# Expert stage of a two-layer kernel: attended pairs are turned one step earlier on SyncE's queue, and GpSimd's two jobs of a step change places

## The chip, the cores and the metric

The kernel runs on one core of a Trainium2 chip. The metric is device time in microseconds (us): the time of one execution. Lower is better. About 0.2% (3.5 us here) is what a measurement of this kernel can tell from no change.

## The reference

Two layers, each of the form `x = x + s * silu(f)`, over 4 x 2048 tokens of width 256. What matters here is layer 0:

```
xn = layernorm(x)
s  = linear attention of xn, 16 heads of 16:
     q, k = elu(.) + 1;  kv = sum_n k v;  z = 1 / (q . sum_n k + 1e-6)
     out  = (q kv z) @ w_out.T + b_out
g  = mixture of 16 experts, 2 of them for each token:
     h = silu(x W1 + b1) * (x W3 + b3);  h = [sqrt(|h|^2 + 1), h]
     o = h W2 + b2;                      o = [sqrt(|o|^2 + 1), o]
     (plus one shared expert, and a normalised sum over the chosen experts)
```

Layer 1 (retention and a feed-forward net with four-bit weights) is not touched by the change.

## The kernel before, in words

The program is a chain of phases with a barrier of all engines between them. The change lies in `phase_experts` alone, which runs from about 368 to 679 us of the profiled execution. It does two jobs side by side.

**Experts.** Tokens were gathered into slots by expert, 144 tiles of 128 rows. A step takes two such tiles, so there are 72 steps (`count`). For step n: SyncE turns the rows of two steps at once by a DMA transpose (`turn_rows`, L1465, even steps only); TensorE projects (`project`, L242 with `experts_gT`, closed by the bias matmul of L1554); ScalarE takes a tanh (`gate`, L1625); VectorE multiplies (`hidden`, L1714 and L1718), squares (`square`, L1697) and clamps the sum (`hidden_clamp`, L1704); GpSimd raises it to the power a half (`times`, L1514: one instruction for the root of step n's hidden rows and of step n-5's output rows), called **the root** below; ScalarE rounds to 16 bits (`hidden_hi`, L1630); VectorE takes the rest (`hidden_lo`, L1723); SyncE turns the hidden rows (`turn_hidden`, L1472); TensorE projects down (`down`, L242 with `experts_hT`, closed by L1565); ScalarE copies and squares the outputs (`output`, L1637 and L1639); VectorE clamps (`out_clamp`, L1709); SyncE stores both (`store`, L1478), which waits for the root that belongs to its rows (L1477).

**Attention outputs.** The 64 token tiles go in 32 pairs p, one in every two steps: TensorE `queries` (L1578), ScalarE `negative` (L1607, L1609), VectorE `query` (L1667), ScalarE `query_hi` (L1614), VectorE `query_lo` (L1673), TensorE `numerators` (L1593), VectorE `divide` (L1678, L1680, four of L1686), ScalarE `attended_hi` (L1620: upper halves into `o16`), GpSimd `attended_lo` (L1500: o minus the upper halves into the lower halves of `o16`), called **the lower half** below, and SyncE `turn_attended` (L1485: a DMA transpose of `o16` into `xT_all`), called **the turn** below.

Each engine runs its own list in order. On TensorE, ScalarE and VectorE it is a table of (skew, count, stage): in its step c an engine does stage k for tile c minus the skew, in the order of the table. ScalarE's order within a step is output (skew 7), hidden_hi (3), gate (1), query_hi (3), attended_hi (8), negative (1); VectorE's is out_clamp (7), square and hidden_clamp (2), query (2), hidden_lo (3), hidden (1), query_lo (3), divide (6). SyncE's list has turn_hidden (7), turn_rows (0), store (11), turn_attended (14). GpSimd runs a plain loop over n.

Four waits matter. ScalarE's `attended_hi` of pair p waits until the turn of pair p-2 has landed, as `o16` has two places (`act.wait_ge(s_oT[p.slot], slot_free(p))`, L1619). ScalarE's `hidden_hi` of step n waits for the root of step n (`s_time`, L1628). GpSimd's lower half waits for `attended_hi` (`s_ohi`, L1499), and its root waits for both clamps of VectorE (`s_te`, `s_teo`). TensorE's `numerators` of pair p wait for `divide` of pair p-1 (`s_o`, L1587), since they share one place in the accumulators.

TensorE reads twelve steps' expert numbers into registers at once (`pe.load`, in `experts`), ahead of a `down`.

Of the kernel before, what the change touches and what calls it, by code (L numbers as in the profile page):

```python
# [104 lines left out]
def done(t):  # L105
    return t.n + (LAG + 1)
# [63 lines left out]
def unrolled(count, stages, slots=LAG):  # L170

    depth = max(skew for skew, _ in stages)
    for s in range(count + depth):
        for skew, stage in stages:
            if 0 <= s - skew < count:
                stage(Tile(s - skew, (s - skew) % LAG, (s - skew) // LAG, (s - skew) % slots))
# [51 lines left out]
def prime(eng, *sems):  # L228
    for s in sems:
        eng.sem_inc(s, LAG)  # L230


def through(eng, passed):

    eng.sem_inc(passed, 1)
# [1177 lines left out]
def phase_experts(nc, ps, E16, B16, ones2, power, tile_expert, slots_dram, rows_dram, late, kv_sum, kvm16, blocks, heads,  # L1413
# [4 lines left out]
    count = SLOT_TILES // U  # L1418
    OLAG = 5
    N = U * P  # L1420
    with Phase(nc, "experts") as ph:
# [33 lines left out]
        @block.sync  # L1455
        def _(sp):
            by_pair = rows_dram.rearrange("(t k p) d -> t p k d", k=U, p=P)
            slots = slots_dram.rearrange("(t r) d -> t r d", r=2 * U * P)

            def turn_rows(t):  # L1460

                if t.n % 2 == 0:
                    if t.n >= 6:
                        sp.wait_ge(s_up, t.n - 5 + LAG + 1)
                    sp.dma_start_transpose(gT[:, t.pair % 3].rearrange("p c k m -> p c (k m)"), slots[t.pair]  # L1465
                                           ).then_inc(s_gT[t.pair % 3], 16)

            def turn_hidden(t):
                sp.wait_ge(s_hlo, done(t))
                if t.n >= 4:  # L1470
                    sp.wait_ge(s_down, t.n - 4 + LAG + 1)
                sp.dma_start_transpose(hT[:, t.n % 4].rearrange("p a k m -> p (a k) m"),  # L1472
                                       hs16[:, t.n % 4].rearrange("p a k m -> p (a k m)")).then_inc(s_hT[t.n % 4], 16)

            def store(t):
                sp.wait_ge(s_oc, done(t))
                sp.wait_ge(s_time, t.n + OLAG + LAG + 1)  # L1477
                sp.dma_start(by_pair[t.n], os[t.n % 4]).then_inc(s_store[t.n % 4], 16)  # L1478

            def turn_attended(t):  # L1480
                p = t.n // 2
                if t.n < TILES and t.n % 2 == 0:
                    sp.wait_ge(s_ohi, p + LAG + 1)
                    sp.wait_ge(s_olo, p + LAG + 1)
                    sp.dma_start_transpose(xT_all[:, t.n:t.n + U].rearrange("p k c m -> p (k c) m"),  # L1485
                                           o16[:, p % LAG].rearrange("p k a d -> p (k a d)")).then_inc(s_oT[p % LAG], 16)
            unrolled(count, [(7, turn_hidden), (0, turn_rows), (11, store), (14, turn_attended)])
            for u in range(4):
                sp.wait_ge(s_store[u], 16 * (count // 4))
            for u in range(LAG):  # L1490
                sp.wait_ge(s_oT[u], 16 * (TILES // U // LAG))

        @block.gpsimd
        def _(pool):
            prime(pool, s_time, s_olo)
            pool.wait_ge(s_one, 1)

            def attended_lo(p):
                pool.wait_ge(s_ohi, p + LAG + 1)  # L1499
                pool.tensor_tensor(o16[:, p % LAG, :, 1], o[:, p % LAG], o16[:, p % LAG, :, 0], ALU.subtract).then_inc(s_olo, 1)  # L1500

            def times(n):

                u, o = n % LAG, n - OLAG
                if n < count:
                    pool.wait_ge(s_te, n + LAG + 1)
                    if n >= 4:
                        pool.wait_ge(s_hlo, n - 4 + LAG + 1)
                if o >= 0:
                    pool.wait_ge(s_teo, o + LAG + 1)  # L1510
                    pool.wait_ge(s_store[o % 4], 16 * (o // 4))
                through(pool, s_pass)
                which = slice(0 if n < count else 1, 2)
                pool.tensor_tensor(rows[:, n % 4, which, :, 0], se[:, u, which], power[:, which], ALU.pow).then_inc(s_time, 1)  # L1514

            for n in range(count + OLAG):
                if n % 2 == 0 and 0 <= n - 6 < TILES:
                    attended_lo((n - 6) // 2)
                times(n)

        @block.tensor
        def _(pe):
# [1143 lines left out]
```

## Time and profile before

| | us |
|---|---|
| device time, median of 3 executions | 1747.19 (1745.15 to 1748.41) |
| device time of the profiled execution | 1746.23 |
| span of the profiled execution, first to last instruction | 1744.4 |
| TensorE busy | 1357.3 (78%) |
| VectorE busy | 1399.7 (80%) |
| ScalarE busy | 1220.6 (70%) |
| GpSimd busy | 1171.9 (67%) |

The phases run one behind another, so a stage's time is read from its own stretch. The expert stage in full flow goes from the first lower half (394.04 us) to the last (659.26 us): 31 periods of one pair each. In the views, PE is TensorE's matmuls, PEld its weight loads, DVE is VectorE, ACT ScalarE, POOL GpSimd, and SPq SyncE's queue. A row of the timeline gives start, duration, engine, line, operation, the names it writes and reads, and in brackets how long the engine had been idle before it and what ended that.

### The profile page before, as it was taken

Reading aid. Unit: us, or ns where it says so; the run is one execution under the profiler, and the core shown is the slowest. Engines: PE = TensorE matmul, PEld = TensorE weight load, DVE = VectorE, ACT = ScalarE, POOL = GpSimd, SP = SyncE. Lnnn points to the kernel's source line nnn. Section 1 sums busy time; section 2 is a strip of 40 time slices with the busy share of each in tenths; the row PEclk is TensorE's granted clock in tenths of the full one; section 3 lists DMA queues with packets and bytes.
Section 4 is the critical chain, followed back from the end, with each engine's and each line's share of the span. In section 5 each row is a group of like instructions: output and inputs, shape, how many; then the busy total and the mean of one; then the engine's idle time right before and its main releaser. Section 6 shows DMA issues by size and latency. Waiting matters only on the chain. (4 is left out here: it accounts for less than half of the span.)

```text
span 1744.4 us, 63801 instructions
## 1 busy us (share of the span) xinstructions
PE 1357.3 (78%) x21833; PEld 957.1 (55%) x21834; DVE 1399.7 (80%) x3774; ACT 1220.6 (70%) x3356; POOL 1171.9 (67%) x1293
## 2 busy tenths in 40 slices
PE   3539999979888985146526999999987899999857
PEld 2515555557666763124313666666664566666646
DVE  7878888868777764898858999999984688888748
ACT  7817888857777764657657888888754677777645
POOL 6838888733333435777416999999874677877747
PEclk9999999989999997575768999999999999999969
DMA  8726778879888786667634666556552122222238
GB/s 256 236 87 179 208 208 205 204 153 182 178 187 185 185 181 172 210 222 231 211 102 100 126 125 131 124 122 133 108 113 59 45 54 53 51 53 54 49 102 292
DMA packets 495357, 256.27 MB, mean 147 GB/s; under 512 B 359357, under 2 KB 484864, under 8 KB 494720
## 3 DMA queue, kind: packets, MB, share of 16 engines
q1 hardware_dynamic: 482658, 219.11, 52.5%
q0 software_dynamic: 12576, 35.67, 6.3%
q8 instruction: 60, 0.98, 0.2%
q14 instruction: 63, 0.52, 0.1%
HBM read 79.52 MB, written 73.44 MB: 88 GB/s over the span
## 5 line engine op out<-in xcount | busy, mean ns | idle before, releaser
L242 PE MATMUL ps<-all_late,l_xq_T 128*128 128x352 f16 x1536 | 252.0, 316 | 62.5 <-DMA l_xq_T<-l_apart 35.1
L242 PEld LDWEIGHTS ps<-all_late,l_xq_T 128*128 (+1 forms) x1536 | 146.6, 99 | 154.1 <-DVE ffn_h L740 46.7
L242 PE MATMUL ps<-l0moe_W,all_xT_all 128*128 128x16 f16 (+2 forms) x1152 | 190.2, 312 | 29.4 <-ACT all_xT_all L941 22.3
L242 PE MATMUL ps<-l_Wq,all_xT_all 128*128 128x256 f16 x384 | 82.0, 377 | 117.6 <-DVE both_y L1962 111.5
L2357 POOL TENSOR_TENSOR all_late<-ret_pm,all_late 128x512 f16<-128x512 f32 x128 | 145.6, 1159 | 19.2 <-ACT all_late L2263 19.2
L242 PEld LDWEIGHTS ps<-l0moe_W,all_xT_all 128*128 128x128 f16 x1152 | 83.9, 100 | 112.1 <-ACT all_xT_all L941 26.0
L648 PE MATMUL ps<-all_late,ffn_hT 128*128 128x256 f16 x1088 | 130.8, 275 | 8.7 <-ACT l_xq_T L712 4.8
L1500 POOL TENSOR_TENSOR experts_o<-l0moe_kv_sum,experts_o 128x512 f16<-128x512 f32 x32 | 37.1, 1161 | 135.9 <-ACT experts_o L1620 135.9
L242 PEld LDWEIGHTS ps<-l_Wq,all_xT_all 128*128 128x128 f16 x384 | 47.5, 130 | 143.1 <-DVE both_y L1962 120.9
L648 PEld LDWEIGHTS ps<-all_late,ffn_hT 128*128 128x128 f16 x1088 | 106.4, 98 | 28.5 <-issue 6.2
L1514 POOL TENSOR_TENSOR all_late<-experts_se,all_mhalf 128x4 f32<-128x4 f32 (+1 forms) x77 | 78.4, 1018 | 63.0 <-DVE experts_se L1704 54.6
L242 PE MATMUL ps<-moe_E,experts_gT 128*128 x864 | 116.7, 276 | 3.4 <-DVE all_late L1718 3.4
L2285 DVE TENSOR_TENSOR ret_pm<-ps,l_apart 128x1024 f32<-128x1024 f32 x64 | 78.4, 1225 | 37.2 <-PE ps L2130 22.9
L393 POOL TENSOR_TENSOR ffn_h<-ffn_fq_val,ffn_h 128x704 f16<-128x704 f32 x64 | 97.6, 1525 | 13.4 <-ACT ffn_h L388 13.4
L446 POOL TENSOR_TENSOR ffn_fq_val<-ffn_fq_big,ffn_fq_step 128x704 f32<-128x704 bf16 x64 | 89.5, 1399 | 12.5 <-POOL ffn_h L393 8.6
L242 PE MATMUL ps<-l_W,all_xT_all 128*128 128x512 f16 x384 | 95.5, 387 | 2.5 <-DVEq L2053 2.5
L242 PEld LDWEIGHTS ps<-moe_E,experts_gT 128*128 128x128 f16 x864 | 80.8, 99 | 18.1 <-issue 5.0
L2226 ACT ACTIVATE all_xT_all<-ps 128x256 f32 (+1 forms) x64 | 24.6, 384 | 93.1 <-PE ps L2190 93.1
L2245 ACT ACTIVATE all_late<-ps,l_apart 128x512 f16<-128x512 f16 x128 | 81.4, 695 | 11.6 <-PE ps L2145 11.5
L1884 ACT ACTIVATE both_junk<-both_y 128x255 f16<-128x255 f32 x128 | 51.5, 403 | 52.6 <-issue 45.4
L242 PE MATMUL ps<-moe_E,experts_hT 128*128 x432 | 70.1, 278 | 19.3 <-ACT l0moe_W L1639 6.7
L433 ACT ACTIVATE ffn_fq_big<-ps 128x704 bf16<-128x704 f32 x64 | 48.4, 756 | 51.3 <-DVE ps L426 51.2
(303 smaller groups left out, 4598.0 us busy)
## 6 DMA issues: line engine op xcount, KB each, us to landing
rows_dram<-all_late SPq DMA_DIRECT2D x72, 256.0 KB, 2.4
ret_v<-ret_vpad SPq DMA_DIRECT2D x256, 64.0 KB
front_xin<-x SPq DMA_DIRECT2D x16, 512.0 KB, 4.7
x_dram<-front_x SPq DMA_DIRECT2D x16, 512.0 KB, 5.4
all_late<-x_dram SPq DMA_DIRECT2D x64, 128.0 KB, 2.2
z_dram<-all_late SPq DMA_DIRECT2D x64, 128.0 KB
both_zin<-z_dram SPq DMA_DIRECT2D x16, 512.0 KB, 4.7
both_xin<-x SPq DMA_DIRECT2D x16, 512.0 KB, 4.5
```

Of the source, the lines that this page charges most:

```text
L242: mm = pe.matmul(out, lhs[a], rhs[b], start=first and n == 0, stop=last and n == 2, skip_group_check=True)
L393: eng.tensor_tensor(lo, self.shaped(t, hi), hi, ALU.subtract).then_inc(self.lo, 1)
L433: act.activation(self.big[:, u], self.work[u], ACT.Abs, scale=self.MAGIC).then_inc(self.mg, 1)
L446: pool.tensor_tensor(self.b3(self.val[:, u]), self.b3(self.big[:, u]), self.wide(self.step[:, u, 0:self.blocks]), ALU.mult).then_inc(self. ...
L648: ins = pe.matmul(down_ps, hT[:, t.slot, c % both], DN[:, c], start=c == 0, stop=c == both + FFC - 1, skip_group_check=True)
L1500: pool.tensor_tensor(o16[:, p % LAG, :, 1], o[:, p % LAG], o16[:, p % LAG, :, 0], ALU.subtract).then_inc(s_olo, 1)
L1514: pool.tensor_tensor(rows[:, n % 4, which, :, 0], se[:, u, which], power[:, which], ALU.pow).then_inc(s_time, 1)
L1884: ins = act.activation(junk[k][:, g, 1:D], y[:, t.n % ROWS, g, 1:D], ACT.Square, accum_out=ss[:, i % LAG, k, g:g + 1])
L2226: act.activation(yT_all[:, bass.ds(t.n, 1)].rearrange("p o c m -> p (o c) m"), yps, ACT.Copy, scale=1 / Y_SCALE).then_inc(s_yev, 1)
L2245: ins = act.activation(kx16[:, t.slot4].rearrange("p a c s e j -> p (a c s) e j")[:, :, e], src, ACT.Copy, scale=parity[:, e:e + 1])
L2285: dve.tensor_tensor(pm[:, t.slot4], sps, causal[:].unsqueeze(1).to_broadcast([P, 4, RC]), ALU.mult).then_inc(s_p, 1)
L2357: ins = pool.tensor_tensor(p16[:, u, 1, r], pm[:, u, r], p16[:, u, 0, r], ALU.subtract)
```

## The change

Two edits. On SyncE's list the turn of a pair moves from skew 14 to skew 13: from the end of an even step to the end of the odd step before it. In GpSimd's loop the root of a step goes ahead of the lower half that stands in the same turn of the loop.

```diff
-            unrolled(count, [(7, turn_hidden), (0, turn_rows), (11, store), (14, turn_attended)])
+            unrolled(count, [(7, turn_hidden), (0, turn_rows), (11, store), (13, turn_attended)])
...
             for n in range(count + OLAG):
+                times(n)
                 if n % 2 == 0 and 0 <= n - 6 < TILES:
                     attended_lo((n - 6) // 2)
-                times(n)
```

The orders of TensorE, VectorE and ScalarE stay as they are. SyncE's queue in full flow, two steps of the kernel before, from an odd step's hidden turn on (`experts_hT` are hidden rows, `experts_gT` the slots' rows, `all_xT_all` the attended pair, `rows_dram` the store):

```order
L1472 DMA_TRANSPOSE experts_hT<-experts_hs 128x4x128
L1478 DMA rows_dram<-all_late 128x2x256
L1472 DMA_TRANSPOSE experts_hT<-experts_hs 128x4x128
L1465 DMA_TRANSPOSE experts_gT<-slots_dram 128x4x512
L1478 DMA rows_dram<-all_late 128x2x256
L1485 DMA_TRANSPOSE all_xT_all<-experts_o 128x8x128
```

The same two steps of SyncE's queue with the change:

```order
L1472 DMA_TRANSPOSE experts_hT<-experts_hs 128x4x128
L1478 DMA rows_dram<-all_late 128x2x256
L1485 DMA_TRANSPOSE all_xT_all<-experts_o 128x8x128
L1472 DMA_TRANSPOSE experts_hT<-experts_hs 128x4x128
L1465 DMA_TRANSPOSE experts_gT<-slots_dram 128x4x512
L1478 DMA rows_dram<-all_late 128x2x256
```

The turn has moved past one store, one row turn and one hidden turn: it closes the step that has two other transfers, not the one that has three.

GpSimd at the head of the stage, what the change takes out and puts in (L1514 is the root, L1500 the lower half):

```order
-L1514 TENSOR_TENSOR all_late<-experts_se,all_mhalf 128x4 x6
-L1500 TENSOR_TENSOR experts_o<-l0moe_kv_sum,experts_o 128x2x256
-L1514 TENSOR_TENSOR all_late<-experts_se,all_mhalf 128x4 x2
-L1500 TENSOR_TENSOR experts_o<-l0moe_kv_sum,experts_o 128x2x256
...
+L1514 TENSOR_TENSOR all_late<-experts_se,all_mhalf 128x4 x7
+L1500 TENSOR_TENSOR experts_o<-l0moe_kv_sum,experts_o 128x2x256
+L1514 TENSOR_TENSOR all_late<-experts_se,all_mhalf 128x4 x2
+L1500 TENSOR_TENSOR experts_o<-l0moe_kv_sum,experts_o 128x2x256
```

The first lower half now stands behind seven roots, not six; after that the pattern of two roots and one lower half is the same, but the lower half stands behind the root of its even step and ahead of the odd step's.

## Rows read from the trace of the kernel before

**Rows 1.** The page's head: span of the profiled execution.

```profile
span 1744.4 us, 63801 instructions
```

**Rows 2.** Windows: busy us and instructions of PE, PEld, DVE, ACT, POOL; clock; DMA share; GB/s.

```profile
394.04:659.26 265.22, 227.97 (x2069) 179.58 (x2067) 201.25 (x805) 184.60 (x551) 99.40 (x93) 0.98 0.84 182
```

**Rows 3.** Waits of ACT, 394.04 to 659.26: total us, times, longest.

```profile
ACT experts_o L1620 <- DMA all_xT_all<-experts_o: 38.8, 28, 3.7
ACT experts_hs L1630 <- POOL all_late L1514: 35.0, 31, 1.3
```

**Rows 4.** Waits of PE, same stretch.

```profile
PE ps L1593 <- DVE l0moe_kv_sum L1686: 19.7, 19, 2.7
```

**Rows 5.** Timeline of one pair, 505.8 to 509.8.

```profile
505.83 0.17 DVE L1704 TENSOR_SCALAR experts_se<-experts_ss 128x2 f32<-128x2 f32 x1
506.15 0.69 DVE L1667 SCALAR_TENSOR_TENSOR l0moe_W<-ps,l0moe_W 128x512 f32<-128x512 f32 x1
506.76 0.41 DVE L1723 TENSOR_TENSOR experts_hs<-all_late,experts_hs 128x256 f16<-128x256 f32 x1
507.02 1.18 POOL L1500 TENSOR_TENSOR experts_o<-l0moe_kv_sum,experts_o 128x512 f16<-128x512 f32 x1 [4.60 <-ACT experts_o L1620]
508.15 1.01 POOL L1514 TENSOR_TENSOR all_late<-experts_se,all_mhalf 128x4 f32<-128x4 f32 x1
509.31 0.42 ACT L1630 ACTIVATE experts_hs<-all_late 128x256 f16<-128x256 f32 x1 [1.16 <-POOL all_late L1514]
509.71 0.49 PE L1593 MATMUL ps<-l_kvm,experts_q 128*128 x4 [1.27 <-DVE l0moe_kv_sum L1686]
```

**Rows 6.** Timeline, SPq and ACT, 505.5 to 514.8.

```profile
505.50 0.53 SPq L1478 DMA_DIRECT2D rows_dram<-all_late  x1
...
511.46 1.29 SPq L1485 DMA_TRANSPOSE all_xT_all<-experts_o  x1
...
512.84 1.24 SPq L1472 DMA_TRANSPOSE experts_hT<-experts_hs  x1
...
514.78 0.63 ACT L1620 ACTIVATE experts_o<-l0moe_kv_sum 128x512 f16<-128x512 f32 x1 [1.20 <-DMA all_xT_all<-experts_o]
```

**Rows 7.** Timeline, POOL and DVE, 523.5 to 525.0.

```profile
523.55 1.16 POOL L1500 TENSOR_TENSOR experts_o<-l0moe_kv_sum,experts_o 128x512 f16<-128x512 f32 x1 [4.03 <-ACT experts_o L1620]
...
523.73 1.26 DVE L1723 TENSOR_TENSOR experts_hs<-all_late,experts_hs 128x256 f16<-128x256 f32 x1
```

**Rows 8.** Windows of two long pairs (first and last of seven) and of ten pairs together.

```profile
401.22:411.48 10.26, 8.49 (x81) 6.87 (x80) 9.50 (x35) 6.23 (x19) 3.31 (x3) 1.00 0.99 191
624.88:634.97 10.09, 9.02 (x85) 7.11 (x83) 9.62 (x36) 6.11 (x19) 3.33 (x4) 1.00 0.71 153
...
533.31:616.04 82.73, 71.72 (x665) 55.88 (x663) 62.09 (x257) 60.85 (x180) 31.81 (x30) 1.00 0.85 191
```

**Rows 9.** Timeline, PE: two downs of one pair's distance; first and last of five gaps.

```profile
500.60 0.49 PE L242 MATMUL ps<-moe_E,experts_hT 128*128 x3
...
507.40 0.49 PE L242 MATMUL ps<-moe_E,experts_hT 128*128 x3
...
408.93 0.50 PE L242 MATMUL ps<-moe_E,experts_hT 128*128 x3 [1.55 <-issue]
...
614.75 0.50 PE L242 MATMUL ps<-moe_E,experts_hT 128*128 x3 [2.05 <-ACT l0moe_W L1639]
```

**Rows 10.** Waits of SyncE's queue, 394.04 to 659.26.

```profile
SPq L1472 <- DVE experts_hs L1723: 38.1, 30, 2.8
SPq L1465 <- PE ps L1554: 12.8, 11, 2.5
```

**Rows 11.** Timeline, POOL and DVE, 482.8 to 484.9.

```profile
482.85 2.09 POOL L1514 TENSOR_TENSOR all_late<-experts_se,all_mhalf 128x4 f32<-128x4 f32 x2
...
483.01 0.29 DVE L1697 SCALAR_TENSOR_TENSOR all_late<-all_late 128x127 f32<-128x127 f32 x1
...
484.47 0.42 DVE L1723 TENSOR_TENSOR experts_hs<-all_late,experts_hs 128x256 f16<-128x256 f32 x1 [0.75 <-ACT experts_hs L1630]
```

## The prediction

> **What bounds the kernel now.** I read the page's head first for the span, 1744.4 us [rows 1]; the execution's own time is 1746.23 us, 0.96 us under the median of the three shown, and the sum is made against it. The phases stand one behind another, so only the expert stage can move. I then read its windows: in the 265.22 us between the first and the last lower half [rows 2] 31 pairs pass, one in 8.56 us, and no engine is full there: TensorE 227.97 us, VectorE 201.25, ScalarE 184.60, GpSimd 99.40, the transfers 0.84 of the time. So what is to be found is a loop of waits.
>
> The waits of ScalarE show it. Of its 80.6 us without work, 73.8 are two waits: 38.8 us for the turn of the pair two back to land, and 35.0 us for the root [rows 3]. Busy and these two together are 258.4 of 265.22 us: ScalarE is either at work or held by exactly the two things the change moves. Without them it needs 191.4 / 31 = 6.2 us for a pair.
>
> That these holds reach TensorE is seen in one pair [rows 5]. VectorE's clamp has ended at 506.00, so the root could have run then; but GpSimd's list has the lower half ahead of it, and that waits for ScalarE until 507.02. The root therefore starts at 508.15, ScalarE stands 1.16 us and goes on at 509.31. The same kind of hold one step earlier made gate, hidden and divide late, and TensorE's numerators start at 509.71 after 1.27 us of idle. Over the stage that last wait alone is 19.7 us [rows 4].
>
> A third thing costs time. Usually VectorE's hidden_lo takes 0.41 us [rows 5]; at 523.73, begun 0.18 us after a lower half on GpSimd, it takes 1.26 us and ends just behind it [rows 7]. The timeline has eight such cases in the stage, and all but the first open a long pair, seven of 9.8 to 10.3 us, 69.97 us together [rows 8]. The other 24 pairs take (265.22 - 69.97) / 24 = 8.14 us; the longest stretch without one, ten pairs from 533.31 to 616.04, 8.27 [rows 8].
>
> The Trainium skill says why, in "SBUF — State Buffer", section "SBUF: two separate sides": VectorE and GpSimd share a port pair as an exclusive lock, and a VectorE operation with two SBUF inputs stands still until a GpSimd operation that began earlier is over. The 1.26 us of the row agree.
>
> **The change, part by part.** No instruction is added or removed; TensorE, ScalarE and VectorE keep their orders.
>
> *Root ahead of the lower half.* In the pair shown [rows 5] the root can start at 506.00 to 506.3 and be over by 507.0 to 507.3. ScalarE asks for it at 509.31 - 1.16 = 508.15, so this hold goes to nothing, with about 0.9 us to spare: 35.0 us off ScalarE. What is now queued behind the root is the lower half: it starts at about 507.2 where it was 507.02. Who waits for it: the turn, and divide two pairs later; neither is near. The next root, in the odd step, is not due before the next clamp, half a period on (8.56 / 2 = 4.3 us), and the lower half's 1.18 us fits between.
>
> *The collision.* The lower half now cannot start before the clamp and the root behind it are over: 0.17 + 1.01 = 1.18 us after the clamp starts at the earliest. Hidden_lo starts 0.93 us after the same clamp (506.76 against 505.83). So hidden_lo goes first, and the eight blocked cases go, with 0.25 us to spare. If only this went, the pair would take 8.14 us: 31 x 0.42 = 13 us.
>
> *Turn one step earlier.* The turn of 511.46, which let ScalarE go at 514.78, 3.32 us later, would follow the store of 505.50, so start at 506.1 and land at 509.4 [rows 6]. ScalarE asks at 514.78 - 1.20 = 513.58. Margin 4 us: the 38.8 us go. The turn's own waits are met in the new place: the store ahead of it waits for the odd step's root, which on GpSimd stands behind the lower half of that pair. SyncE's queue carries the same 1.29 us for each pair; it now stands ahead of the even step's hidden turn (in this pair until 506.1 + 1.29 = 507.4) and no longer ahead of the odd step's, which it held until 512.84 [rows 6]. By the tables hidden_lo has skew 3 and down skew 6 (EXPERT_LAG), so a hidden turn has two steps of room, and neither costs time while the queue as a whole keeps up.
>
> *What binds next.* ScalarE loses 2.4 us of holds for each pair, more than others let it use. **TensorE:** one pair's distance between two downs with no gap between is 507.40 - 500.60 = 6.80 us; five times in the stage, every twelve steps, a down starts 1.55 to 2.51 us late, at the pace at which the expert numbers are read (10.9 us in all, 0.35 for a pair) [rows 9]. That makes 7.15. **Transfers:** 0.84 x 8.56 = 7.2 us for a pair. **SyncE's queue:** idle for at least 50.9 us [rows 10], so at most (265.22 - 50.9) / 31 = 6.9. The floor is 7.2 us for a pair; with every pair in step with it, the stage gives back 31 x 1.36 = 42 us. The other end is 8.27, the pace where only collisions were absent: 9 us. A loss is bounded by the collision pairs, below. Between 7.2 and 8.27 I take 7.65: the named holds are twice the room above the floor, so most of it should be used, but three resources at 6.9 to 7.2 seldom interlock without gaps, and transposes on SyncE's queue stretch as transfers crowd. That is **31 x (8.56 - 7.65) = 28 us**, 13 of them from the collisions and 15 from ScalarE's holds. 1746.2 - 28 = **1718 us**. Nothing behind the stage takes it back: the next phase starts at a barrier. The stage's tail has no pairs left to gain on and counts as nothing; its cover is the chain of hidden turns and downs, which the earlier turn leaves freer, and if that were wrong it would be one turn, 1.3 us.
>
> **Rivals.**
>
> *The transfers take over early.* The turns now crowd behind each other, the transfers are busy 0.84 on average and 0.99 in the window of 401.22 [rows 8], and hidden turns land late. For: that window. Against: the share is below 1 in the other two windows, and the queue has idle time. Then the pair stays at about 8.2: 31 x 0.36 = 11 us, 1735 us.
>
> *Nothing measurable comes through.* ScalarE's holds are only moved: what it no longer waits for at the turn, it waits for at the gate or the output, on TensorE. It would show as a pair of 8.45 to 8.67 us, 1743 to 1750 us; taken at 8.56, 1746. This holds too if the turn does not in fact come earlier, because the store ahead of it waits for its root. Against: the numerators' 19.7 us of idle follow from ScalarE's lateness, and the collision gain does not need ScalarE.
>
> *Slower: the root itself holds up hidden_lo.* The root now runs from 506.2 to 507.2, across hidden_lo's start at 506.76 in every pair, and the lower half follows without a gap. If VectorE stands until both are over, each pair becomes a collision pair of 9.99 us: 31 x 1.43 = 44 us more, 1791 us. It decides from the first pair on, wherever hidden_lo starts inside a root. Against it: two roots run from 482.85 to 484.94, and inside them a squaring with two inputs takes 0.29 us and a hidden_lo 0.42 us, their usual times [rows 11]. The root's 1.01 us is for four elements a partition, so it can hardly read for all of it.
>
> By the rule of "SBUF — State Buffer", same section of the Trainium skill, the lock is held for the whole instruction by whichever began first, and would make this rival the forecast. The rows just named disagree for the root, and the measurement decides; but they show few cases.
>
> **How the numbers follow.** Forecast (all three holds go, the pair at 7.2 to 8.0): 0.61. Transfers: 0.23. Nothing: 0.10. Root blocks: 0.06. Faster by over 0.2% (3.5 us) is the first two, 0.84; the same 0.10; slower 0.06. The range runs from the floor, 1746 - 42 = 1704, to the pace without collisions, 1746 - 9 = 1737, with 1 us for the distance to the median: 1704 to 1738. It takes in the transfers' case and leaves out the last two, 0.16.
>
> **What would show it.** Right: ScalarE's waits for the turn and for the root near zero; no hidden_lo over 0.5 us; the stage from first to last lower half near 237 us; numerators' wait on divide well under 19.7 us; new waits of ScalarE on TensorE. The first rival: transfers' share near 1 and hidden turns of over 1.5 us. Nothing: ScalarE's idle time as before under other names. Root blocks: hidden_lo of a microsecond and more in most even steps. The prediction is wrong if ScalarE's two holds go and the stage still takes 256 us or more, or if they stay.

## The result, and the profile after

The changed kernel takes 1719.92 us (median of 8 runs, 1715.69 to 1721.58) where the kernel before, run beside it, takes 1748.09 us. The ratio is 0.9836, 95% interval 0.9826 to 0.9847: 28.7 us faster. The forecast was 1718 us and 28 us. In what follows a ratio is turned into us with 1748.

The windows view of the changed kernel, from the first lower half to the last (columns as in [rows 2]):

```profile
394.92:631.06 236.14, 222.59 (x2057) 175.46 (x2056) 191.84 (x803) 183.68 (x551) 97.66 (x94) 0.99 0.95 204
```

236.14 us where [rows 2] have 265.22: 31 pairs at 7.62 us, no longer 8.56. The stage gives 29.1 us, the whole of the difference. Busy times have hardly changed; the transfers' share has gone from 0.84 to 0.95, as the same transfers now pass in less time.

The waits of ScalarE in the same stretch (total us, times, longest):

```profile
ACT experts_th L1625 <- PE ps L1554: 32.6, 30, 2.8
ACT all_late L1637 <- PE ps L1565: 10.7, 18, 2.2
...
ACT experts_o L1620 <- DMA all_xT_all<-experts_o: 2.2, 2, 1.7
ACT experts_hs L1630 <- POOL all_late L1514: 1.0, 1, 1.0
```

The two holds of [rows 3] have gone from 73.8 to 3.2 us. ScalarE now waits for TensorE: for a project at the gate (L1625), for a down at the output (L1637). TensorE's own waits:

```profile
PE ps L242 <- issue: 7.0, 4, 2.1
...
PE ps L1593 <- DVE l0moe_kv_sum L1686: 1.0, 3, 0.6
```

The numerators' wait for divide is 1.0 us, not the 19.7 of [rows 4]; what is left is mostly the gap ahead of a down every twelve steps. One pair, from the timeline of the changed kernel:

```profile
522.54 0.64 ACT L1620 ACTIVATE experts_o<-l0moe_kv_sum 128x512 f16<-128x512 f32 x1
...
522.78 0.17 DVE L1704 TENSOR_SCALAR experts_se<-experts_ss 128x2 f32<-128x2 f32 x1
...
523.15 1.01 POOL L1514 TENSOR_TENSOR all_late<-experts_se,all_mhalf 128x4 f32<-128x4 f32 x1 [1.91 <-DVE experts_se L1704]
...
523.65 1.28 SPq L1485 DMA_TRANSPOSE all_xT_all<-experts_o  x1
523.70 0.42 DVE L1723 TENSOR_TENSOR experts_hs<-all_late,experts_hs 128x256 f16<-128x256 f32 x1
...
524.13 1.16 POOL L1500 TENSOR_TENSOR experts_o<-l0moe_kv_sum,experts_o 128x512 f16<-128x512 f32 x1
```

Against [rows 5]: the root starts 0.37 us behind the clamp, hidden_lo runs inside it in its usual 0.42 us, and the lower half follows. ScalarE's upper halves (522.54) wait for nothing. Over all 72 steps hidden_lo keeps to its time (min, median and max in ns, then first and last start), where eight of them took 1.0 to 1.3 us in the kernel before:

```profile
L1723 DVE TENSOR_TENSOR experts_hs<-all_late,experts_hs x72: 415/418/426, 379.1 to 639.9; 128x256 f16<-128x256 f32 x72
```

### The profile page after: what moved, and what is told of

Read it like the earlier page. It is cut to its first block and busy times, and to the rows that moved or that the text cites. A ratio compares the mean times of both kernels' runs of the same rounds, so it can differ in the third digit from the quotient of the medians.

```text
span 1716.4 us, 63801 instructions
## 1 busy us (share of the span) xinstructions
PE 1353.9 (79%) x21833; PEld 953.6 (56%) x21834; DVE 1391.8 (81%) x3774; ACT 1219.0 (71%) x3356; POOL 1170.6 (68%) x1293
## 5 line engine op out<-in xcount | busy, mean ns | idle before, releaser
L1514 POOL TENSOR_TENSOR all_late<-experts_se,all_mhalf 128x4 f32<-128x4 f32 (+1 forms) x77 | 76.3, 992 | 170.3 <-DVE experts_se L1704 161.5
L1848 POOL DMA_INDIRECT both_y<-rows_dram,moe_pos_lo x64 | 68.4, 1069 | 23.4 <-issue 19.2
L1848 POOL DMA_INDIRECT both_ob<-rows_dram,moe_pos_hi x64 | 66.6, 1041 | 24.8 <-issue 18.0
```

What stands on the lines that cost most here:

```text
L1848: pool.indirect_dma_start(dst[:, slot, k], None, rows_dram, at).then_inc(arrived[slot], 16)
```

## The experiments

All times are medians of five or more runs, beside the kernel before on the same chip. "Pair" is the distance of the first and the last lower half, over 31.

**One edit at a time.** Each kernel has one of the two edits alone; the two diffs are against the changed kernel. First the root ahead of the lower half, with the turn back in its old place:

```diff
-            unrolled(count, [..., (11, store), (13, turn_attended)])
+            unrolled(count, [..., (11, store), (14, turn_attended)])
```

> The root goes ahead of the lower half, the turn stays at skew 14. Theory of holds (ScalarE's wait for the root, its wait for the turn and the collisions each lie on the path): the root's hold and the collisions go, the turn's hold of 1.0 to 1.4 us for a pair stays, so ScalarE needs 6.0 + 1.3 = 7.3 us and the pair takes 7.8 to 8.1 us: 14 to 24 us faster than the kernel before, about 1730. Rival (the gain is SyncE's queue, evened out by the turn's new place; the root's order matters little): at most 5 us faster, 1743 or more.

Measured: ratio 0.9895 (0.9875 to 0.9915), 18 us faster, 1727.72 us; pair 7.98 us. As the theory of holds had it. ScalarE's waits (here and in the runs that follow taken from about 390 us to just behind the stage):

```profile
ACT experts_o L1620 <- DMA all_xT_all<-experts_o: 49.3, 28, 3.8
...
ACT experts_hs L1630 <- POOL all_late L1514: 1.6, 4, 0.6
```

The root's hold is gone and the turn's has grown, from 38.8 to 49.3 us: part of what was freed is lost at the next wait of the same engine. Then the turn moved alone:

```diff
             for n in range(count + OLAG):
-                times(n)
                 if n % 2 == 0 and 0 <= n - 6 < TILES:
                     attended_lo((n - 6) // 2)
+                times(n)
```

> The turn goes to skew 13, the lower half stays ahead of the root. Theory of holds: the turn's hold goes, the root's hold of 1.1 us for a pair and the collisions stay; the collisions come in at least as many pairs, as ScalarE runs earlier against VectorE: the pair takes 8.2 to 8.5 us, 3 to 12 us faster than before, about 1740. Rival (SyncE's queue): 20 us faster or more, 1728 or less.

Measured: ratio 0.9862 (0.9840 to 0.9883), 24 us faster, 1722.5 us; pair 7.70 us. This missed the theory's 3 to 12 us and lies beyond the rival's 20. ScalarE's waits, then hidden_lo over the stage, then one pair of the timeline:

```profile
ACT experts_hs L1630 <- POOL all_late L1514: 26.8, 29, 1.3
ACT all_late L1637 <- PE ps L1565: 17.2, 24, 2.4
```

```profile
L1723 DVE TENSOR_TENSOR experts_hs<-all_late,experts_hs x72: 415/420/1253, 378.1 to 641.7; 128x256 f16<-128x256 f32 x72
```

```profile
518.45 1.16 POOL L1500 TENSOR_TENSOR experts_o<-l0moe_kv_sum,experts_o 128x512 f16<-128x512 f32 x1 [1.79 <-ACT experts_o L1620]
...
519.07 0.82 DVE L1723 TENSOR_TENSOR experts_hs<-all_late,experts_hs 128x256 f16<-128x256 f32 x1
```

Collisions stand in 29 pairs here (hidden_lo of 0.8 to 1.25 us), more than three times as many as before, and the kernel is still 24 us faster. What the change has over this run, the 29 collisions and the root's hold of 26.8 us together, is 5 us (0.4 to 9 by the two intervals). So a collision did not cost what the prediction gave for it. The two edits alone give 18 and 24 us, together 29: they take away holds of one and the same loop, and the second finds only what the first has left.

**Is it the collision, or the queue, or when the turn lands?** First the kernel before with the collision taken away alone:

```diff
                 pool.wait_ge(s_ohi, p + LAG + 1)
+                pool.wait_ge(s_hlo, 2 * p + 5 + LAG + 1)
                 pool.tensor_tensor(o16[:, p % LAG, :, 1], ...)
```

> The kernel before, with one wait more: GpSimd's lower half waits until hidden_lo of the same step has run, so that the two cannot meet. Both orders and the turn stay as before. Theory of holds (the collision causes the long pairs): no hidden_lo over 0.5 us, no pair of 9.5 us or more outside the ends, the pair takes 8.1 to 8.3 us: 8 to 13 us faster than before, though the root behind the lower half starts up to 0.5 us later in the pairs that collided. Rival (a long pair is only the even-out of short ones before it, and the collision a symptom): within 3 us of before, or slower by the later root.

Measured: ratio 0.9993 (0.9979 to 1.0007): no difference. Hidden_lo takes 0.42 us on average over the stage and collides nowhere. ScalarE's waits for the root rise by 6 us (36.0 in the same stretch, 390 to 665 us, of the kernel before), those for the turn fall by 9:

```profile
ACT experts_hs L1631 <- POOL all_late L1515: 42.2, 33, 2.3
ACT experts_o L1621 <- DMA all_xT_all<-experts_o: 30.0, 25, 3.0
```

(The added line moves the numbers by one.) The two holds together hardly change, 72.2 us for 74.8, and neither does the time. Nor have the long pairs gone, though the theory asked for none of 9.5 us or more: one of 10.00 us, from lower half to lower half, stands here, and four of 9.3 to 9.5.

```profile
514.20 1.15 POOL L1501 TENSOR_TENSOR experts_o<-l0moe_kv_sum,experts_o 128x512 f16<-128x512 f32 x1 [4.33 <-DVE experts_hs L1724]
...
524.20 1.16 POOL L1501 TENSOR_TENSOR experts_o<-l0moe_kv_sum,experts_o 128x512 f16<-128x512 f32 x1 [5.90 <-DVE experts_hs L1724]
```

As the root here is later by the same edit, this run alone leaves open what a collision costs. The same edit on top of the turn moved alone:

> The turn moved alone (skew 13, the lower half ahead of the root), and the lower half made to wait until hidden_lo of its step has run: no collisions, and a root that is later still. If the collisions cost nothing and it is ScalarE's wait for the root that counts: no faster than the turn moved alone (1722.5), and up to 10 us slower by the later root, 1722 to 1732. Rival (the collisions cost, 0.8 us in most pairs there): faster than the turn moved alone, down to the change, 1720 or less.

Measured: ratio 0.9918 (0.9903 to 0.9934), 14 us faster than before and so 10 us slower than the turn moved alone, at 1731.39 us; pair 8.11 us. No collision at all, where the turn moved alone has 29, and the kernel loses. What it loses by is ScalarE's wait for a root that has become later:

```profile
ACT experts_hs L1631 <- POOL all_late L1515: 59.0, 30, 2.4
```

59.0 us where the turn alone has 26.8. So the root's hold counts for more than the collisions. This run too changes both at once, so it does not price a collision; the bound is the 5 us above, for 29 of them and the root's hold together. Why they cost so little is not shown: what waits for hidden_lo is SyncE's queue, which has two steps of room, but VectorE's later work in the step starts later too.

Next, the even queue with a late turn:

```diff
-            unrolled(count, [..., (11, store), (13, turn_attended)])
+            unrolled(count, [..., (11, store), (15, turn_attended)])
```

> The changed kernel with the turn at skew 15: at the end of an odd step as in the change, so the queue is as even, but one step later than in the kernel before. Theory of holds (what counts is when the turn lands): the turn comes two steps later than in the change, its hold returns and is longer than before, 2 to 4 us for a pair: the pair takes 8.5 us or more and the kernel 1745 or more. Rival (what counts is that the queue is even): as the change, 1720.

Measured: ratio 1.0020 (1.0006 to 1.0034), 1749.69 us; pair 8.61 us. The queue is as even as in the change and the whole gain is gone, the root's part too:

```profile
ACT experts_o L1620 <- DMA all_xT_all<-experts_o: 82.3, 30, 4.8
```

And the reverse, the queue left as it was and the wait taken off by room:

```diff
-        o16 = ph.sb("o16", [P, LAG, U, 2, D], F16)
+        o16s = ph.sb("o16", [P, LAG, U, 2, D], F16)
...
+        o16 = [o16s[:, 0], o16s[:, 1], late[:, third:third + U * 2 * D]...]
...
-                    act.wait_ge(s_oT[p.slot], slot_free(p))
+                    act.wait_ge(s_oT[u], 16 * (t.n // 6))
```

> The kernel before, both orders as before, with three places for the attended pairs in 16 bits where it has two, so that ScalarE waits for the turn of three pairs back, not two (the third place is room that two scratch tiles give up; ScalarE's loop is unrolled by twelve steps, not four). Theory of holds, as the earlier runs left it (the turn's landing closes a loop over two pairs): the turn's hold goes, the root's hold and the collisions stay, and the time is that of the turn moved alone, 1718 to 1726. Rival (the turn's new place in SyncE's queue is what helps): the queue is as uneven as before, 1740 or more.

Measured: ratio 0.9889 (0.9867 to 0.9911), 19 us faster, 1729.12 us; pair 7.80 us. Three us past the upper end expected, far from the rival's 1740. ScalarE no longer waits for the turn at all, and waits 27.7 us for the root, as with the turn moved alone:

```profile
ACT experts_hs L1635 <- POOL all_late L1516: 27.7, 27, 1.2
ACT all_late L1642 <- PE ps L1567: 15.6, 18, 3.1
```

So what counted at SyncE was when the turn lands against ScalarE's two places, not how evenly its queue is filled. Hidden_lo collides 29 times, as with the turn moved alone. This kernel's gaps ahead of a down, from 450 us on, are 2.3 to 2.8 us where those of the turn moved alone are 1.5 to 2.0. The four pairs that hold them take 2.8 us more together, of the 3.0 us by which this kernel's stage is longer (241.7 for 238.7); why its gaps are longer was not tried.

**What binds now.** Four edits of the changed kernel. First, TensorE's project without its bias matmul (the hidden layer lacks its bias):

```diff
-                               (w(0, c * up, up), w(1, c * up, up)), c == 0, False)
-                    ins = pe.matmul(hp[t.slot][:, k], ones2[:], B16[:, bass.ds(e * EB, up)], start=False, stop=True, ...)
+                               (w(0, c * up, up), w(1, c * up, up)), c == 0, c == C - 1)
```

> The changed kernel; TensorE leaves out the bias matmul of each project (two in a step; the hidden layer lacks its bias). Theory A (TensorE's own work is the bound after the change): 2 x 0.108 us less in each of 72 steps, 12 to 16 us faster than the change, 1705 to 1708. Theory B (a loop through ScalarE and VectorE is the bound: project, gate, ScalarE's odd step, output, VectorE's even step, divide, numerators): the project lies in that loop too, so 5 to 13 us faster. Theory C (the transfers, 0.95 busy, are the bound): no change, 1718 to 1722.

Measured: ratio 0.9770 (0.9751 to 0.9789), 11.5 us below the change's ratio; 1707.76 us. Of the 15.6 us of matmuls left out (72 x 2 x 0.108) three quarters come through. That lies in theory B's 5 to 13 us and just under theory A's 12 to 16, so this run alone does not choose between them.

Second, ScalarE without one of its passes:

```diff
-                act.activation(qe[:, p.slot], qps[p.slot], ACT.Relu, scale=-1 / WS).then_inc(s_qn, 1)
-                act.wait_ge(s_qn, done(p))
-                act.activation(qe[:, p.slot], qe[:, p.slot], ACT.Exp, scale=-1.0, bias=log_ws[:]).then_inc(s_qe, 1)
+                act.activation(qe[:, p.slot], qps[p.slot], ACT.Exp, scale=-1e-6, bias=log_ws[:]).then_inc(s_qe, 1)
```

> The changed kernel; ScalarE leaves out one of the two passes of negative (0.59 us in every odd step; the queries' feature map is wrong by that). Theory A (TensorE's work): within 3 us of the change. Theory B (the loop through ScalarE's odd step): the loop spans two pairs and is 0.6 us shorter, 0.3 us for a pair, 6 to 12 us faster, 1708 to 1714. Theory C (the transfers): no change.

Measured: ratio 0.9825 (0.9803 to 0.9846), 1.9 us below the change's, with an interval that holds it. ScalarE, the engine that set the pace before, can lose 0.59 us a pair with little effect or none: four pairs just ahead of 546 us take 29.4 us, where the change's take 29.6.

Third, the turn replaced by a small transfer:

```diff
-                    sp.dma_start_transpose(xT_all[:, t.n:t.n + U]..., o16[:, p % LAG]...).then_inc(s_oT[p % LAG], 16)
+                    sp.dma_start(xT_all[:, t.n, 0, 0:8], o16[:, p % LAG, 0, 0, 0:8]).then_inc(s_oT[p % LAG], 16)
```

> The changed kernel; the turn is replaced by a plain transfer of 8 elements a partition, in the same place of the queue (the attended pairs are not turned). Theory A and B: within 4 us of the change, as neither the queue nor the transfers are the bound. Theory C (the transfers or the queue are the bound): a quarter of the transposed data and 0.8 us of 7 on the queue go, so 10 us faster or more, limited by TensorE at 1708.

Measured: ratio 0.9802 (0.9780 to 0.9824), 5.9 us below the change's (2 to 10 by the two intervals); 1711.65 us. By itself that lies between the theories. The traces part them. Five pairs in full flow, between the same two lower halves, of the change and of this kernel:

```profile
509.35:546.55 37.20, 34.79 (x328) 27.39 (x325) 31.34 (x131) 29.56 (x89) 15.75 (x16) 1.00 0.95 217
```

```profile
509.27:546.46 37.19, 35.26 (x332) 27.72 (x329) 31.29 (x131) 29.56 (x89) 15.73 (x16) 1.00 0.74 177
```

With a transfers' share of 0.74 for 0.95 the five pairs take the same time. So neither the transfers nor the queue set the pace in full flow, and theory C is out there. Of the 5.9 us by which this kernel's stage is shorter in the profiles (230.3 for 236.1), 3.9 lie in the last two pairs, where the change waits 2.75 us for a hidden turn (628.16), and 1.6 in two pairs from 546.5 on, where the change has a lower clock (last section).

Fourth, another order on VectorE and ScalarE:

```diff
-                            (2, TILES, each_pair(query)),
...
-                            (6, TILES, each_pair(divide))], 4, 12, 13)
+                            (6, TILES, each_pair(divide)),
+                            (2, TILES, each_pair(query))], 4, 12, 13)
```

(and ScalarE's `negative` ahead of `query_hi`.)

> The changed kernel; VectorE's query moves behind divide in its step, and ScalarE's negative ahead of query_hi, which takes 0.69 us out of the chain from ScalarE's output through divide to TensorE's numerators. Theory A (TensorE's own work is the bound): within 4 us of the change. Theory B (that loop is the bound): 6 us faster or more.

Measured: ratio 0.9822 (0.9801 to 0.9843), 2.4 us below the change's; 1716.25 us, within what theory A allowed. It leaves out no work, and its ratio is the lowest of the kernels of which that is so, but its interval holds the change's ratio.

**The gap every twelve steps.** TensorE's read of expert numbers, one word in every step:

```diff
-                if j == 0:
-                    pe.load(words, tile_expert[0:1, bass.ds(n, WORDS)])
+                pe.load(words[j:j + 1], tile_expert[0:1, bass.ds(n, 1)])
```

> The changed kernel; TensorE reads one step's expert number in each step, not twelve at once every twelve steps. If the gap of 1.5 to 2.2 us ahead of a down every twelve steps is the read of twelve words: it goes, or spreads over twelve steps behind running matmuls: 6 to 9 us faster than the change, 1711 to 1714, and no idle of over 1 us ahead of a down in full flow. Rival (a read costs about the same whatever its length, and cannot hide): 1.5 us in every step, 60 us slower or more. Rival (the gap is the loop's branch, every twelve steps too): no change, the gaps stay.

Measured: ratio 0.9934 (0.9916 to 0.9952), 17 us slower than the change; pair 8.32 us. TensorE's waits, 395 to 630 us:

```profile
PE ps L242 <- issue: 23.6, 28, 1.6
```

28 gaps of 0.8 us on average, about one in each pair, stand where 4 of 1.75 stood. So a read of one word leaves most of a microsecond, and about every other one does not hide; none of the three outcomes came, neither 6 to 9 us gained nor 60 lost nor no change. The loop's branch is not out either. Where TensorE's loop of twelve steps starts again (460.49, 513.36, 565.78) the gap is still 1.45 to 1.59 us, though one word is read there; elsewhere it is mostly 0.6 to 1.2:

```profile
513.36 0.50 PE L242 MATMUL ps<-moe_E,experts_hT 128*128 x3 [1.45 <-issue]
...
539.23 0.50 PE L242 MATMUL ps<-moe_E,experts_hT 128*128 x3 [0.95 <-issue]
```

Where the loop has ended, one word leaves 0.93 us here (617.49) and twelve leave 1.71 in the change (593.64). So the read has a part in the gap, and a longer read a larger one; where the loop starts again, something of the loop seems to have a part too.

Next, twenty-four words at once:

```diff
-WORDS = 12
+WORDS = 24
...
-                           (0, TILES, queries), (5, TILES, each_pair(numerators)), (0, count, project)], 12, 12, 4)
+                           (0, TILES, queries), (5, TILES, each_pair(numerators)), (0, count, project)], 24, 24, 1)
```

> The changed kernel; TensorE reads twenty-four steps' expert numbers at once, so three reads in the stage and not six (its loop is 24 steps long, run once). If a read has a cost that hardly depends on its length: three gaps of about 2 us go, and what TensorE loses at a lower clock behind a gap, 4 to 9 us faster than the change, 1711 to 1716. If the cost goes by the word: as the change, 1718 to 1722.

Measured: ratio 0.9882 (0.9860 to 0.9903), 8 us slower than the change, where 4 to 9 faster or no difference was expected. The gaps of the read are 2 and not 4, of 2.3 and 2.9 us, longer than with twelve words. Behind both, the granted clock is 0.86 and 0.84 for some 10.5 us, where the change has one such stretch (last section). And other waits stand beside them:

```profile
PE ps L242 <- DMA experts_hT<-experts_hs: 7.7, 10, 1.9
PE ps L1593 <- DVE l0moe_kv_sum L1686: 5.7, 13, 0.7
PE ps L242 <- issue: 5.3, 2, 2.9
```

TensorE now waits for hidden turns that land late, ScalarE for the turn again (27.7 us). Early pairs go at 6.6 to 7.7 us, then the transfers fall behind. Why they do in this kernel, and not where TensorE had less to do (the first of these four), the runs leave open; its TensorE code is longer, and no run takes that apart.

## Why the prediction was right, and where its steps were not

**The loop of holds: right.** ScalarE's two waits were the pace, both went to nearly nothing, and the stage from first to last lower half takes 236.14 us for a forecast of 237. The pair takes 7.62 us for 7.65.

**The collisions: wrong.** "13 of them from the collisions and 15 from ScalarE's holds" is the step that failed. Collisions cost little: with more than three times as many the kernel gained 24 us; with none, at the price of a later root, it gained nothing on the kernel before and lost 10 us on the turn moved alone. The seven long pairs were read as their effect. But with no collision the third run still has a pair of 10.00 us and four of 9.3 to 9.5, and its mean pair is 8.47 us, not 8.14. In the kernel before, four of the seven follow a pair of 7.2 to 7.6 us, so that long and short pairs alternate there and the mean of the others, 8.14, holds the short halves; the other three start 9 to 10 us behind one of the gaps ahead of a down (461.49, 514.69, 614.75). That a short pair brings ScalarE early both to its wait for the turn and to the lower half, so that a collision and a long wait follow it together, fits the first four, but no run shows it.

With the turn moved, 29 collisions and the root's hold together are worth 5 us (0.4 to 9). With the turn in its old place no run takes the collisions away without making the root later, so that all of the 28 us belong to ScalarE's holds is argued there, not shown. That the time came out with a wrong split is in part luck: 7.65 was picked between the floor, which does not depend on the split, and 8.27, which stood for absent collisions.

**The turn: right in kind, without a price of its own.** Alone it brings 24 of the 29 us, the root alone 18, and on top of the turn the root adds 5. The prediction split one room into shares, as if each hold had its own.

**What binds next: right for TensorE, but its term was too small.** Theory A fits best: three quarters of the work left out on TensorE come through, of that left out on ScalarE little or nothing; by the intervals of that run and of the new order, up to 6 us or so could lie elsewhere. The prediction had 7.15 us for a pair, 6.80 without a gap and 0.35 for the gaps. In the changed kernel five pairs that no gap lengthens take 37.20 us, 7.44 each, and the mean with the gaps is 7.62. The transfers do not make the difference, as the five pairs take the same time without the turn. Part of it is pauses between matmuls that the busy time does not show: a down starts 0.34 us behind the start of the matmul before it at 529.44, and 0.11 us at 525.95. What sets these pauses stays open. The 0.45 us that the prediction laid on top of its floor, as a judgement, is about what they and the gaps came to.

**The slower rival: refuted.** The root does not hold up hidden_lo: 415 to 426 ns in all 72 steps, with hidden_lo inside the root as at 523.70. The Trainium skill, "SBUF — State Buffer", section "SBUF: two separate sides", has a lock held for the whole instruction by the first comer. By that rule hidden_lo would have stood at the root; the trace disagrees for this root of four elements a partition, and agrees for the lower half of 512 (hidden_lo of 1.00 to 1.32 us in the eight cases of the kernel before).

**The first rival** was half there: the transfers' share is 0.95, yet TensorE waited for a hidden turn once in the stage, for 2.8 us, and full flow is as fast with the share at 0.74.

## What to carry to other kernels

When one engine is always either at work or held, price its holds as one room above the next floor, not each by itself: here edits worth 18 and 24 us alone gave 29 together. A long stretch that always shows some event is not yet its effect; ask what brought both, and take the event away, in the changed kernel too. Where an engine's queue and a buffer's depth meet, the moment a transfer is issued decides: one step later undid everything, one more place in the buffer did nearly the same as one step earlier.

## What the runs showed of the hardware that was not expected

A gap on TensorE costs more than itself at times. In the changed kernel one pair of 10.88 us begins behind a gap of 2.15 us ahead of a down (546.30): the windows view has the granted clock of that stretch at 0.84, between the levels of 1.2 and 2.4 GHz, and the timeline has twelve queries in 2.64 us that take 1.48 us at 523.11:

```profile
546.55:557.43 10.88, 10.88 (x91) 8.89 (x89) 6.47 (x28) 6.98 (x22) 3.14 (x4) 0.84 0.78 175
```

```profile
546.30 0.50 PE L242 MATMUL ps<-moe_E,experts_hT 128*128 x3 [2.15 <-issue]
...
547.34 2.64 PE L1578 MATMUL ps<-all_xT_all,l_Wq 128*128 x12
```

Other gaps of 1.5 to 1.7 us in the same stage had no such sequel. The length of the gap alone does not decide it: in the kernel before, the 9.5 us behind a gap of 2.35 us (461.49) have a granted clock of 0.82, those behind one of 2.51 us (565.42) have 1.00, and with three places a gap of 2.83 us (457.24) is followed by 1.00. What decides it, the runs leave open.

A read of registers by TensorE's queue leaves mostly 0.6 to 1.2 us of idle for one word, 1.7 us for twelve where the loop does not start again (593.64), and 2.3 to 2.9 for twenty-four, where matmuls before it do not cover it.
